# Order of the 64-channel queries and the second expanded queries in every slot, and of loads and products in the first slots

### What does this kernel compute?

```
x = x + cross_attention(layernorm(x), ctx)     # x: 64 x 128 x 512, ctx: 64 x 128 x 128, fp32
x = x + expert_ffn(layernorm(x))               # 8 experts, 2 of them for each row

cross_attention, for each of 16 heads h:
  q_big  = rope((xn @ Wq[h].T) @ w_kc_q[h])    # 512 -> 128 -> 384 channels
  kv_r   = rope(ctx)
  q_r    = q_big @ W_qr[h]                     # 384 -> 64 channels
  k_r    = kv_r @ W_kr[h]                      # 128 -> 64 channels
  attn   = softmax(q_r @ k_r.T)
  out   += (attn @ kv_r) @ w_kc_kv[h].T @ Wo[h].T
```

### What was edited?

In slots 2 to 128 the 64-channel queries stand ahead of the transposes of the probabilities, and the second side's expanded queries ahead of the context; ScalarE takes q_r ahead of the transposed probabilities in these slots. In all slots VectorE makes the half-tile rope products (rope_halves) ahead of the low parts of the transposed probabilities, and the scales are taken later on ScalarE. The value products of pairs 0 and 1 move to slots 0 and 1, those of pairs 2 to 7 stay in slots 4 to 9. At the start the turned context is loaded and rotated ahead of the plain one, the plain one is rotated in slot 1, the router's constants are loaded in slot 10, and eight transposes of the identity stand ahead of the first transposes of x.

```diff
+QUERIES_FIRST = range(2, STEPS + 1)
+WARM = 8
...
+            def queries_first(self):
+                return self.n in QUERIES_FIRST
+
+            def value_pair(self):
+
+                if self.n in (0, 1):
+                    return self.n
+                return self.n - 2 if 4 <= self.n < PAIRS + 2 else None
...
 sync:
+            def load_kv(g):
+                if g == 1:
+                    sp.wait_ge(kv_roped, 1)
+                else:
+                    sp.wait_ge(kvt_lo_done, max(g, 1))
+                sp.dma_start(kv_raw, kv_groups[g]).then_inc(kv_loaded, 16)
...
             def load_kvt(g):
-                sp.wait_ge(kv_roped, g + 1)
+                if g > 0:
+                    sp.wait_ge(kv_roped, g + 1)
...
-            sp.dma_start(tab_kv[:], rope_kv).then_inc(consts_loaded, 16)
             sp.dma_start(tab_q[:], rope_q).then_inc(consts_loaded, 16)
-            sp.dma_start(kv_raw, kv_groups[0]).then_inc(kv_loaded, 16)
             sp.dma_start(tab_kvt[:], rope_kv_t).then_inc(kvt_loaded, 16)
+            load_kvt(0)
...
-            load_kvt(0)
-            sp.dma_start(router[:], router_in).then_inc(moe_loaded, 16)
-            sp.dma_start(before[:], before_in).then_inc(moe_loaded, 16)
+            sp.dma_start(tab_kv[:], rope_kv).then_inc(consts_loaded, 16)
...
 gpsimd:
+                if t.n == 1:
+                    pool.wait_ge(consts_loaded, 32)
+                    rotate_context(0)
...
-            pool.wait_ge(consts_loaded, 32)
-            rotate_context(0)
+            rotate_turned(0)
             pool.wait_ge(kr_hi_done, 1)
...
-            rotate_turned(0)
...
 scalar:
+                if t.queries_first():
+                    take_q_r(t)
                 if t.runs(2):
                     take_probs_t(t, 0)
                     take_probs_t(t, 1)
-                if t.splits(2):
+                if t.value_pair() is not None and n > 0:
                     v_hi(t, 1)
+                if not t.queries_first():
+                    take_q_r(t)
...
 vector:
                 if t.runs(0):
                     rope_last(n, 0, p % 2)
+                    rope_halves(n, 0)
                 if t.runs(2):
                     rest_of_probs_t(t, 0)
                     rest_of_probs_t(t, 1)
                 behind_probs(t)
-                if t.runs(0):
-                    rope_halves(n, 0)
...
 tensor:
-                if t.splits(2):
-                    if t.splits(3):
-                        pe.wait_ge(v_lo_done, 2 * t.pair(3) + 2)
+                if t.value_pair() is not None:
                     v_product(t, 0)
                 keys(t)
                 out_product(t, 3)
+                if t.queries_first():
+                    reduced_queries(t)
+                    beside_queries(t)
                 if t.runs(2):
                     transpose_probs(t, 0)
                     transpose_probs(t, 1)
-                if t.splits(2):
-                    pe.wait_ge(v_lo_done, 2 * t.pair(2) + 1)
+                if t.value_pair() is not None and n > 0:
                     v_product(t, 1)
+                if t.queries_first():
+                    expand(t, 1)
+                    mix_context(t)
+                    return
                 reduced_queries(t)
                 beside_queries(t)
                 if t.runs(2):
                     mix_context(t)
                 expand(t, 1)
+                if n == 0:
+                    v_product(t, 1)
...
+            for _ in range(WARM):
+                nc.tensor.transpose(ps_big[0][:, 0:P], ident[:], ident[:])
```

More of the change, by code:

```diff
@@ L457, in slot @@
                         store_out(following - 2)
+                if t.n == PAIRS + 2:
+                    sp.dma_start(router[:], router_in).then_inc(moe_loaded, 16)
+                    sp.dma_start(before[:], before_in).then_inc(moe_loaded, 16)
                 if t.routes(4, 1) is not None:
@@ L487, in slot @@
                     load_turned(t.g + 1)
-                    sp.wait_ge(kvt_lo_done, t.g + 1)
-                    sp.dma_start(kv_raw, kv_groups[t.g + 1]).then_inc(kv_loaded, 16)
+                if t.n == 1:
+                    load_kv(0)
+                if t.p == (2 if t.g == 0 else 1) and t.has_next_group():
+                    load_kv(t.g + 1)
                 load_v(t)
@@ L492, in slot @@
                     store_v(t.pair(2))
-                    if t.splits(1):
+                    if t.splits(1) and t.n >= 3:
                         load_v_raw(t.pair(1))
@@ L499, in slot @@
                 load_kcq(t, 1)
+                if t.n == 0:
+                    load_v_raw(1)
                 if t.p == 4 and t.has_next_group():
@@ L700, in v_hi @@
             def v_hi(t, side):
-                pair = t.pair(2)
+                pair = t.value_pair()
                 act.wait_ge(v_done, 2 * pair + side + 1)
@@ L766, in middle_part, with last_part @@
                     y_norm(t.routes(0, 2), 1)
+            def last_part(t):
                 if t.p == 5 and t.has_next_group():
                     take_scales(t.g + 1)
-            def last_part(t):
                 if t.p == 6 and t.has_next_group():
@@ L802, in take_probs_t, with take_q_r @@
                                      ACT.Copy).then_inc(pt_hi_done, 1)
+            def take_q_r(t):
+                if not t.runs(1):
+                    return
+                act.wait_ge(q_r_done, t.n)
+                nc.scalar.activation(q_r[:], ps_q[:, :].rearrange("p (b s) -> p b s", b=GB), ACT.Copy).then_inc(q_r_ready, 1)
             def take_ctx(t, half):
@@ L852, in slot @@
                     take_probs_t(t, 1)
-                if t.splits(2):
+                if t.value_pair() is not None and n > 0:
                     v_hi(t, 1)
+                if not t.queries_first():
+                    take_q_r(t)
                 if t.splits(-1):
                     split_hi(t.pair(-1), 2)
[L857 to L860, removed]
+                if n == 0:
+                    v_hi(t, 1)
                 last_part(t)
@@ L1186, in _ @@
                 x_lo(0, b, (ps_rows, ps_s[0], ps_s[1], ps_out)[b])
-            dve.wait_ge(consts_loaded, 32)
+            dve.wait_ge(consts_loaded, 16)
             over_slots(dve, slot)
@@ L1211, in v_product @@
             def v_product(t, side):
-                pair = t.pair(2)
+                pair = t.value_pair()
+                at_least(pe, v_lo_done, 2 * pair + side)
                 if side == 0:
```

### What does the profiler show before the change?

The page is one execution under the profiler, slowest core; times in us unless marked ns, Lnnn a source line. Parts: engine busy times, 40 slices in busy tenths (PEclk is TensorE's granted clock), DMA queues, the critical chain, the costliest instruction groups (busy, mean ns, idle before and its releaser), DMA issues.

```text
span 3292.1 us, 46965 instructions
## 1 busy us (share of the span) xinstructions
PE 3254.2 (99%) x17024; PEld 2360.4 (72%) x17024; DVE 2490.4 (76%) x4460; ACT 1266.5 (38%) x3588; POOL 1845.8 (56%) x1548
## 2 busy tenths in 40 slices
PE   6999999999999999999999999999999999999999
PEld 4777777777777777777777777777777777764444
DVE  5777878787878878787878788787878787764343
ACT  3443434434343434344343434343434434342322
POOL 6755646474655556474646565555746465435444
PEclk9999999999999999999999999999999999999999
DMA  6557564545445454645454454545454544447664
GB/s 248 192 197 213 155 202 138 183 157 182 159 161 181 152 188 140 203 137 191 153 178 160 165 174 156 188 137 203 141 194 146 183 160 137 157 171 266 225 227 162
DMA packets 182261, 581.45 MB, mean 177 GB/s; under 512 B 18832, under 2 KB 33168, under 8 KB 161296
## 3 DMA queue, kind: packets, MB, share of 16 engines
q1 hardware_dynamic: 179728, 575.30, 51.5%
q0 software_dynamic: 2304, 3.15, 0.7%
HBM read 516.19 MB, written 68.48 MB: 178 GB/s over the span
## 4 chain that ended last, share of the span: by engine, by line
PE 95%; DMA 1%; POOL 1%; DVE 1%; ACT 1%; SPq 0%; issue 0%; POOLq 0%
PE ps_q L1283 10%; PE ps_q L1197 8%; PE ps_q L1198 8%; PE ps_q L1199 8%; PE ps_out L1197 7%; PE ps_out L1199 7%; PE ps_out L1198 7%; PE ps_big L1197 5%; PE ps_big L1198 5%; PE ps_big L1199 5%; PE ps_big L1426 5%; PE ps_s L1300 4%; PE ps_s L1307 3%; PE ps_s L1197 2%; PE ps_s L1440 2%; PE ps_s L1199 2%
## 5 line engine op out<-in xcount | busy, mean ns | idle before, releaser
L616 POOL TENSOR_TENSOR rot<-rot,turned 128x512 f32<-128x512 f32 x768 | 981.6, 1293 | 1127.7 <-DVE turned L1103 972.1
L1067 DVE TENSOR_TENSOR acc<-ps_out,acc 128x512 f32<-128x512 f32 x504 | 348.4, 691 | 158.3 <-PE ps_out L1199 144.7
L790 ACT ACTIVATE q_hi<-ps_q 128x512 fp32r<-128x512 f32 x253 | 151.4, 598 | 748.5 <-PE ps_q L1199 748.5
L795 ACT ACTIVATE probs<-ps_s,neg_max 128x128 f32<-128x128 f32 x1024 | 361.3, 371 | 176.7 <-DVE neg_max L1071 176.7
L1197 PE MATMUL ps_out<-v_ring,ctx_hi 128*128 128x512 f32 x1008 | 405.4, 402 | 2.4 <-DVE ctx_lo L1057 2.4
L1197 PE MATMUL ps_q<-xt_hi,wq_ring 128*128 128x512 f32 x1012 | 395.4, 391 | 3.3 <-ACT q_r L859 1.8
L1198 PE MATMUL ps_q<-xt_lo,wq_ring 128*128 128x512 f32 x1012 | 394.9, 390 | 0.0
L1199 PE MATMUL ps_q<-xt_hi,wq_ring 128*128 128x512 f32 x1012 | 394.5, 390 | 0.0
L1199 PE MATMUL ps_out<-v_ring,ctx_lo 128*128 128x512 f32 x1008 | 394.0, 391 | 0.0
L1198 PE MATMUL ps_out<-v_ring,ctx_hi 128*128 128x512 f32 x1008 | 393.5, 390 | 0.0
L1046 DVE TENSOR_TENSOR q_lo<-ps_q,q_hi 128x512 fp32r<-128x512 f32 x253 | 174.9, 691 | 263.8 <-ACT q_hi L790 263.8
(11 more groups left out here) (169 smaller groups left out, 6605.5 us busy)
## 6 DMA issues: line engine op xcount, KB each, us to landing
wq_ring<-wq_split SPq DMA_DIRECT2D x240, 512.0 KB, 3.4
v_ring<-v_split SPq DMA_DIRECT2D x120, 1024.0 KB, 4.9
kcq_ring<-kcq_split SPq DMA_DIRECT2D x240, 384.0 KB, 3.1
wide<-weight_rows SPq DMA_DIRECT2D x16, 2048.0 KB, 9.8
acc<-x_dram SPq DMA_DIRECT2D x32, 512.0 KB, 4.1
attended<-acc SPq DMA_DIRECT2D x32, 512.0 KB, 5.2
y<-attended SPq DMA_DIRECT2D x16, 1024.0 KB, 6.0
kept<-attended SPq DMA_DIRECT2D x16, 1024.0 KB, 12.1
```

What stands on the lines that cost most here:

```text
L616: nc.gpsimd.tensor_tensor(rot[:, at, j], rot[:, at, j], turned[:, j], ALU.add).then_inc(rot_sum, 1)
L795: last = nc.scalar.activation(probs[:, side, b], ps_s[side][:, b * P:(b + 1) * P], ACT.Exp, bias=neg_max[:, side, b:b + 1], accum_out=row_ ...
L1067: nc.vector.tensor_tensor(acc[:, b], out_bank(t.n, b)[:], acc[:, b], ALU.add).then_inc(acc_added, 1)
```

### What were the times without the change?

| what | value |
| --- | --- |
| profiled execution, its own time | 3293.85 us |
| its span in the trace | 3292.1 us |
| TensorE busy (PE) | 3254.2 us, 99% of the span |
| VectorE busy (DVE) | 2490.4 us, 76% |
| GpSimd busy (POOL) | 1845.8 us, 56% |
| ScalarE busy (ACT) | 1266.5 us, 38% |
| chain that ended last | PE 95% |
| TensorE busy from 0 to 30 us | 14.64 us |
| TensorE busy from 30 to 60 us | 23.85 us |
| TensorE busy from 60 to 82 us | 17.07 us, granted clock 0.84 |
| TensorE busy from 1400 to 1800 us | 400.00 us, granted clock 1.00 |

### Faster or slower?

The kernel now needs 1.3% more time.

The kernel after took 3333.73 us (median of 4 runs, 3332.89 to 3334.09), the kernel before 3291.23 us in the same comparison; the ratio is 1.0128, with a 95% interval of 1.0116 to 1.014. The profiled execution after has a span of 3331.0 us, against 3292.1 us before.

A forecast was written before the change was run, and what follows sets the result against it. The prediction took TensorE as the limit in most slots. From 3290 us it added 28 us of new waits over 15 groups and took off 14 us gained in the first slots: 3304 us, range 3280 to 3322.

The forecast's parts named there:

- TensorE is the limit and the later slots can only lose: Steady slots: TensorE has no idle time from 200 to 2600 us, so the new order gains nothing and can only open waits.
- VectorE's chain from the low part of the context (ctx_lo) on comes 2.07 us later against the next query: Steady slots: nine expanded-query matmuls, 2.07 us of TensorE, no longer separate context and next query, so VectorE's chain starts later.
- the waits fall on the second output product: Steady slots: this product needs the accumulator addition, which ended only 0.29 us ahead of it before the change.
- The sizes in these slots, 0.68, 0.75 and 0.25 us: Expected waits in each group: 0.68 us in slot 6, 0.75 in slot 0, about 0.25 in slot 1.
- 0.05 in the others: Remaining slots of each group: expected wait of about 0.05 us, within an estimated 1.9 us a group.
- Gain of 12 to 14 us in the first slots: Start: about 5 us each from half-tile rotation and probabilities waits, fewer low-clock matmuls, less the transposes; 12 to 14 us.
- The end, from slot 126 on: No separate size: about 5 of the 6.9 us of waits for probabilities should go, covered by the 64-channel queries.

### Why was the prediction right in direction and wrong in size?

The prediction was 3304 us, with a range of 3280 to 3322; measured were 3334 us. The main cause of the measured outcome is that the new order leaves VectorE's chain from the context to the accumulator addition too late for the second output product, 58 waits of 38.4 us in all, and more than half of that comes because small routing operations of VectorE (the comparison of the router's scores and the expert weights) are held up by GpSimd: with GpSimd's work of two slots moved behind them, and no order changed, the waits fell from 38.4 to 15.2 us and the kernel from 3333.7 to 3306.1 us. The rest is VectorE's own rope products, which stand in that chain ahead of the addition: with them moved as well, 2.0 us of these waits were left and the kernel took 3287.7 us.

- That TensorE is the limit and the later slots can only lose: right. Away from the new waits the slots have the same lengths as before (22.61 and 22.60 us in slot 4 of a group).
- That VectorE's chain from the low part of the context (ctx_lo) on comes 2.07 us later against the next query, since the second side's expanded queries no longer stand between, and that the waits fall on the second output product: right. In slot 0 of a group ctx_lo starts 0.11 us behind the query instead of 1.96 us ahead of it. With the rope products alone put ahead of ctx_lo the waits went in slots 6, 0 and 1 of a group, and the kernel took 3315.1 us.
- The sizes in these slots, 0.68, 0.75 and 0.25 us: somewhat too large, measured 0.47, 0.59 and 0.08. Part of it is that the addition, with no idle time left ahead of the low part of the query (q_lo), starts 0.60 us behind q_lo and not 0.73 us as before.
- The step that failed is "0.05 in the others": almost no wait in the other five slots of a group, for which the prediction named no row of VectorE. Slots 5 and 7 lost 0.83 and 1.25 us. They follow the slots in which VectorE compares the router's scores and works out the expert weights. Against their queries ctx_lo came 2.90 and 3.00 us later, not 2.07. The prediction carried VectorE's chain over but not GpSimd's: the half-tile rope products moved ahead of these operations, GpSimd's sum follows those products, and behind the sum it had the rotation of the turned context or the scaling of x at hand. It now ran beside the routing, and the comparison took 1.51 us instead of 0.42, the weight 1.21 instead of 0.21. Over the 13 groups in which they meet, 0.83 + 1.25 us is 27 us; 27.6 us came back when GpSimd was made to wait.
- Gain of 12 to 14 us in the first slots: mis-sized, it was 6.2 us. The old waits fell about as foreseen (7.5 to 3.7 us for the half-tile rotation, 6.9 to 0.7 us for the probabilities, 2.9 us of that at the end of the kernel), but new ones came that the prediction does not count: the plain context, now rotated by GpSimd in slot 1, came late (its load landed near 59 us) and held up the sum that the 64-channel queries of slot 2 wait for, 5.9 us, and the second output product of slot 3 waited 1.6 us for the accumulator addition. The first query started at 15.18 instead of 13.26 us, behind the eight transposes of the identity. The time at the lower clock did shrink: the granted clock was 0.50 (1.2 GHz) from 32.5 to 35.7 and from 66.6 to 69.8 us, where before it was so from 30.4 to 37.1 and from 68.0 to 74.6 us. Nor is 6.2 us a fixed number: three kernels with the same start and the new order gained 4.9, 6.6 and 3.2 us up to slot 9.
- The end, from slot 126 on, where the prediction counted a gain within the probabilities' waits, lost 1.5 us; with both causes of the waits taken out it gained 1.4.

Together: 0.83 + 0.47 + 1.25 + 0.59 + 0.08 = 3.2 us a group where 1.9 were predicted, 43.6 us over slots 9 to 125 where the prediction had 28 for all groups, and about half of the gain at the start.

### What carries over to other kernels?

When an operation moves ahead on one engine, follow it to the engines that wait for it, and ask what they will now run beside. A busy engine's idle time ahead of one instruction is slack that a reorder can spend only once, so add up everything that stands in that chain, slot by slot, at the lengths it will have in the new company. And a gain in one place of a repeated pattern is tested best by taking single causes out: here moving GpSimd's work behind the routing gave back 27.6 us alone, moving VectorE's rope products ahead of the context 18.6 us, and both together 46.1.

### What did the runs show of the hardware?

Two engines slowed one another while they worked on different data, VectorE on the router's scores and weights, GpSimd on the context and on x. VectorE operations of 4 to 256 elements a partition whose two inputs are both in SBUF took up to 1.51 us while GpSimd ran its 128x512 operations, and 0.16 to 0.42 us when it did not. The lag operation (the difference of a row's two highest scores) ended at 1596.17, with GpSimd's products at 1596.16; weight ended at 1643.20, with GpSimd's two operations on x at 1643.13. Operations beside them with one input, as the maxima (0.37 us for a batch of four) and the reduction of the logits (0.28 us), kept their lengths in the same stretch. A comparison that began at 1596.10, as one GpSimd instruction ended (1596.16) and ahead of the next (1596.23), went through in 0.41 us, and there the GpSimd addition was the longer one (1.43 instead of 1.28 us).

The Trainium skill says of this, on the page "SBUF — State Buffer", section "Who interferes with whom", that a VectorE instruction with two SBUF inputs contends with a GpSimd instruction that reads SBUF, and, in its section "Summary: rules for kernel authors", that the second of the two to issue is blocked until the first finishes. The trace agrees on the wait: equals, the second comparison of the router's scores, 0.42 us by itself, took 1.51 us and ended 0.28 us behind the GpSimd addition that it met. That the block is complete it does not show, as 0.28 us is less than the operation's own length.

In the profile of the change the eight transposes of the identity at the start did not make the first query faster: its first eight matmuls still stepped at 0.43 us, as before, where later ones step at 0.23 us, and the granted clock was 0.50 (1.2 GHz) from 15.4 to 18.6 us. It is not so in every profile: in three of the five later kernels, which start with the same transposes, the first query stepped at 0.23 us from its second matmul on (granted clock 1.00, 2.4 GHz, from 15.2 to 20 us in the kernel with both GpSimd's work and VectorE's rope products moved). TensorE had stood idle ahead of that query for 1.5 to 1.8 us in these three, for 2.2 us in the change and for 1.5 us in the kernel before; what decides between the two no run here shows.
